# A routed feed-forward layer after sparse attention: the gates' chain moved in every engine's order, put into other PSUM banks, and its ranking written with one difference and a table of ties

### Which function is being tuned?

```python
x = layernorm(x + attn(x))        # 16 heads of 8; each query sees the 64 best-scored keys of its past
logits = xt @ gate_w.T            # xt: tokens x 128, eight experts
scores = softmax(logits, axis=1)
top_scores, sel = top_k(scores, 2)          # on a tie the lower expert wins
# each chosen expert e gets xe = xt * score:
h = silu(xe @ w1[e]) * (xe @ w3[e]);  out += h @ w2[e]
# and a shared expert (w1s, w2s, w3s) takes every token unscaled
x = layernorm(x + out)
```

### Which lines change?

- Unit 0's transposed x1 and transposed gates now use `bank_kv[0]`, its logits `bank_kv[1]` (free after the last candidates), instead of `bank_m`. Unit 1 keeps `bank_m`.
- Unit 0: TensorE transposes x1 in turn 13 (was 12), computes logits at the end of turn 13 (was early in 13), transposes the gates in turn 15 (was 14). VectorE does the attention maxima of a turn ahead of the gates' work, and the whole gates' chain in turn 14 (it was spread over 13 and 14). ScalarE's pieces move to turns 13, 14 and 15.
- Unit 1: VectorE ranks in step 3, right behind the shift, and weighs in step 4; TensorE transposes and ScalarE copies the gates in step 4 (was 5).
- The ranking works on the exponentials, not on the normalised scores. Of the 128x256 operations, equal, times a table, greater, add, reduce (five) become subtract, greater than a table (-1e-37 below the diagonal, 0 elsewhere), reduce (three). The multiplication by 1/sum comes last, on the chosen ones.

```diff
@@ -83,7 +83,8 @@
         "slot": np.broadcast_to(P - 1 - np.arange(KEEP), (P, KEEP)),
 
         "times": np.where(np.arange(QB)[None, :] == r, KEEP - np.arange(QB)[None, :], 1),
-        "lower8": np.broadcast_to(np.tril(np.ones((EXPERTS, EXPERTS)), -1).reshape(1, -1), (P, EXPERTS ** 2)),
+
+        "tie_at": np.broadcast_to(-1e-37 * np.tril(np.ones((EXPERTS, EXPERTS)), -1).reshape(1, -1), (P, EXPERTS ** 2)),
         "head": (r % SLOTS == np.arange(SLOTS)[None, :]),
     }
     return np.concatenate([np.asarray(t[n], np.float32).reshape(P, w) for n, w in CONST_PARTS], axis=1)
@@ -179,9 +180,9 @@
         lexp = sb("lexp", [P, UT, EXPERTS])
         lsum = sb("lsum", [P, UT])
         linv = sb("linv", [P, UT])
-        score = sb("score", [P, UT, EXPERTS])
+        picked = sb("picked", [P, UT, EXPERTS])
+        ahead_by = sb("ahead_by", [P, UT, EXPERTS, EXPERTS])
         better = sb("better", [P, UT, EXPERTS, EXPERTS])
-        equal = sb("equal", [P, UT, EXPERTS, EXPERTS])
         rank8 = sb("rank8", [P, UT, EXPERTS])
         gate = sb("gate", [P, UT, EXPERTS])
         gate_rows = sb("gate_rows", [EXPERTS, UTOK])
@@ -309,6 +310,12 @@
 
         def mask_of(s, k):
             return mask0[:] if k == 0 else mask[:, s, k - 1, :]
+
+        def turned_bank(u):
+            return bank_kv[0] if u == 0 else bank_m
+
+        def logit_bank(u):
+            return bank_kv[1] if u == 0 else bank_m
 
         def banks_of(n):
 
@@ -629,22 +636,30 @@
 
             def turn_x1(u):
                 pe.wait_ge(x1_ready, u + 1)
-                use_bank_m(x1t_ready, u + 1)
+                if u == 0:
+                    pe.wait_ge(mask_ready, nth(0, NCAND))
+                else:
+                    use_bank_m(x1t_ready, u + 1)
                 for t in range(UT):
-                    last = pe.transpose(bank_m[:, t * P:(t + 1) * P], x1[:, u, t, :], ident)
+                    last = pe.transpose(turned_bank(u)[:, t * P:(t + 1) * P], x1[:, u, t, :], ident)
                 last.then_inc(x1t_done, 1)
 
             def gate_logits(u):
-                use_bank_m(lsub_ready, u + 1)
+                if u == 0:
+                    pe.wait_ge(x1t_ready, u + 1)
+                    pe.wait_ge(mask_ready, nth(SEQS - 1, NCAND))
+                else:
+                    use_bank_m(lsub_ready, u + 1)
                 for t in range(UT):
-                    last = mm(bank_m[:, EXPERTS * t:EXPERTS * (t + 1)], x1t[:, u, t * P:(t + 1) * P], gate_w[:])
+                    last = mm(logit_bank(u)[:, EXPERTS * t:EXPERTS * (t + 1)], x1t[:, u, t * P:(t + 1) * P], gate_w[:])
                 last.then_inc(logit_done, 1)
 
             def turn_gates(u):
                 pe.wait_ge(gate_ready, u + 1)
-                use_bank_m(gate_rows_ready, u + 1)
+                if u:
+                    use_bank_m(gate_rows_ready, u + 1)
                 for t in range(UT):
-                    last = pe.transpose(bank_m[0:EXPERTS, t * P:(t + 1) * P], gate[:, t, :], ident)
+                    last = pe.transpose(turned_bank(u)[0:EXPERTS, t * P:(t + 1) * P], gate[:, t, :], ident)
                 last.then_inc(gatet_done, 1)
 
             def up(n):
@@ -669,7 +684,7 @@
                 pe.wait_ge(hid_ready, n + 1)
                 if e == 0:
 
-                    pe.wait_ge(mask_ready, nth(SEQS - 1, NCAND))
+                    pe.wait_ge(gate_rows_ready, 1)
                     pe.wait_ge(kt_lo_ready, nth(SEQS - 1, NCAND))
                 for t in range(UT):
                     last = mm(bank_kv[u][:, t * C:(t + 1) * C], hid[:, n % 2, t * P:(t + 1) * P], w2_sb[:, ORDER[e], :],
@@ -701,25 +716,25 @@
                     logits(i if i < TURNS else None, i - 1 if i else None, between)
                 if i == 0:
                     queries(1)
-                if i == 13:
-                    gate_logits(0)
                 if 1 <= i <= TURNS:
                     subtract_maxima(i - 1)
 
                 if i >= 4 and turn_of(i - 4)[1] % 2 == 1:
                     project_out(turn_of(i - 4)[0], turn_of(i - 4)[1] // 2)
-                if i == 14:
-                    turn_gates(0)
                 if i == 0:
                     turn(1, 1)
                 if i < TURNS and k + 2 <= NCAND:
                     project(s, k + 2)
                 if i == TURNS:
                     up(0)
+                if i == 13:
+                    turn_x1(0)
+                if i == 15:
+                    turn_gates(0)
                 if i >= 2:
                     values(i - 2)
-                if i == 12:
-                    turn_x1(0)
+                if i == 13:
+                    gate_logits(0)
             project_out(0, TILES - 1)
             project_out(1, TILES - 1)
             up(1)
@@ -731,7 +746,7 @@
                     turn_x1(1)
                 if n == 2:
                     gate_logits(1)
-                if n == 5:
+                if n == 4:
                     turn_gates(1)
 
         @block.scalar
@@ -787,7 +802,7 @@
                 act.wait_ge(x1t_done, u + 1)
 
                 act.wait_ge(kv_done, nth(SEQS - 1, NCAND))
-                act.activation(x1t[:, u], bank_m[:], ACT.Copy).then_inc(x1t_ready, 1)
+                act.activation(x1t[:, u], turned_bank(u)[:], ACT.Copy).then_inc(x1t_ready, 1)
 
             def exp_gates(u):
                 act.wait_ge(lsub_ready, u + 1)
@@ -797,7 +812,7 @@
                 act.wait_ge(gatet_done, u + 1)
 
                 wait(act, gate_out, 16 * u)
-                act.activation(gate_rows[:], bank_m[0:EXPERTS, :], ACT.Copy).then_inc(gate_rows_ready, 1)
+                act.activation(gate_rows[:], turned_bank(u)[0:EXPERTS, :], ACT.Copy).then_inc(gate_rows_ready, 1)
 
             def upper_x(n):
 
@@ -828,8 +843,6 @@
             for i in range(TURNS + 1):
                 if 1 <= i and turn_of(i - 1)[1] + 2 <= NCAND:
                     keys(turn_of(i - 1)[0], turn_of(i - 1)[1] + 2)
-                if i == 13:
-                    copy_x1t(0)
                 if i < TURNS and turn_of(i)[1] < NCAND:
                     masks(turn_of(i)[0], turn_of(i)[1] + 1)
                 if i == 0:
@@ -840,14 +853,16 @@
                 if i == 12:
                     norm1(0)
                 if i == 13:
+                    copy_x1t(0)
+                if i == 14:
                     exp_gates(0)
-                if i == 14:
+                if i == 15:
                     copy_gates(0)
                 if 0 <= i - W_HI_AT < len(W_PIECES):
                     w, of = W_PIECES[i - W_HI_AT]
                     act.wait_ge(weights_in, 16 * N_WEIGHTS)
                     act.activation(w_hi[:, w, of, :], w_in[:, w, of, :], ACT.Copy).then_inc(w_hi_ready, 1)
-                if i == 13:
+                if i == 14:
                     upper_x(0)
             upper_x(1)
             for n in range(N_UP):
@@ -991,10 +1006,10 @@
 
             over_e = [P, UT, EXPERTS]
             over_ee = [P, UT, EXPERTS, EXPERTS]
-            GATE_STEPS = 9
+            GATE_STEPS = 7
 
             def gates_shift(u):
-                logits = bank_m[:, 0:UT * EXPERTS].rearrange("p (t e) -> p t e", e=EXPERTS)
+                logits = logit_bank(u)[:, 0:UT * EXPERTS].rearrange("p (t e) -> p t e", e=EXPERTS)
                 dve.wait_ge(logit_done, u + 1)
                 dve.tensor_reduce(lmax[:], logits, AX_X, ALU.max).then_inc(gate_step, 1)
                 dve.wait_ge(gate_step, GATE_STEPS * u + 1)
@@ -1006,28 +1021,21 @@
                 ins.then_inc(gate_step, 1)
                 dve.wait_ge(gate_step, GATE_STEPS * u + at_)
 
-            def pairs_of_scores():
-                return score[:].unsqueeze(2).to_broadcast(over_ee), score[:].unsqueeze(3).to_broadcast(over_ee)
-
-            def gates_softmax(u):
+            def gates_rank(u):
 
                 dve.wait_ge(lexp_ready, u + 1)
-                gate_chain(u, dve.tensor_reduce(lsum[:], lexp[:], AX_X, ALU.add), 2)
-                gate_chain(u, dve.reciprocal(linv[:], lsum[:]), 3)
-                gate_chain(u, dve.tensor_tensor(score[:], lexp[:], linv[:].unsqueeze(2).to_broadcast(over_e), ALU.mult), 4)
-                other, own = pairs_of_scores()
-                gate_chain(u, dve.tensor_tensor(equal[:], other, own, ALU.is_equal), 5)
-                ee = equal[:].rearrange("p t e f -> p t (e f)")
-                gate_chain(u, dve.tensor_tensor(ee, ee, tables["lower8"].unsqueeze(1).to_broadcast(
-                    [P, UT, EXPERTS ** 2]), ALU.mult), 6)
-
-            def gates_choose(u):
-
-                other, own = pairs_of_scores()
-                gate_chain(u, dve.tensor_tensor(better[:], other, own, ALU.is_gt), 7)
-                gate_chain(u, dve.tensor_tensor(better[:], better[:], equal[:], ALU.add), 8)
-                gate_chain(u, dve.tensor_reduce(rank8[:], better[:], AX_X, ALU.add), 9)
-                dve.scalar_tensor_tensor(gate[:], rank8[:], 1.5, score[:], ALU.is_lt, ALU.mult).then_inc(gate_ready, 1)
```

(33 more changed lines are left out.)

### What did one profiled run look like?

The page is one execution under the profiler, slowest core; times in us unless marked ns, Lnnn a source line. Parts: engine busy times, 40 slices in busy tenths (PEclk is TensorE's granted clock), DMA queues, the critical chain, the costliest instruction groups (busy, mean ns, idle before and its releaser), DMA issues.

```text
span 171.3 us, 4800 instructions; the slowest of 8 cores (161.2 to 171.3 us)
## 1 busy us (share of the span) xinstructions
PE 132.1 (77%) x1950; PEld 97.8 (57%) x1950; DVE 105.2 (61%) x268; ACT 66.6 (39%) x142; POOL 90.9 (53%) x105
## 2 busy tenths in 40 slices
PE   1715749899999999996827996959949909999920
PEld 1211216567777777774725775749837808888820
DVE  7028464447779988986693645675774229559342
ACT  2501134124444555558421235179606133255200
POOL 8703504989996679987434380476600053853020
PEclk9999999999999999999995589999987995799996
DMA  6684116940000000000000494000000890002002
GB/s 156 70 203 110 29 23 118 279 131 4 4 6 6 4 0 4 6 4 4 0 4 4 154 182 161 0 4 0 0 0 4 151 312 31 2 2 61 0 0 61
DMA packets 11239, 9.81 MB, mean 57 GB/s; under 512 B 5569, under 2 KB 8386, under 8 KB 11218
## 3 DMA queue, kind: packets, MB, share of 16 engines
q1 hardware_dynamic: 10640, 9.25, 21.6%
q10 hardware_dynamic: 578, 0.26, 0.9%
HBM read 7.97 MB, written 0.56 MB: 50 GB/s over the span
## 4 chain that ended last, share of the span: by engine, by line
PE 27%; DVE 13%; issue 7%; ACT 3%; POOL 2%; POOLq 1%; DVEq 0%; ACTq 0%
PE bank_b L483 8%; PE bank_kv L483 7%; PE bank_a L483 5%; PE bank_o L483 4%; DVE probs L1040 2%; ACT x L782 2%; DVE equal L1021 1%; PE bank_m L483 1%; DVE rowmax L938 1%; PE bank_m L647 1%; DVE rden L944 1%; DVE q_hl L1034 1%; DVE equal L1019 1%; PE bank_m L634 1%; POOL xe L433 1%
## 5 line engine op out<-in xcount | busy, mean ns | idle before, releaser
L397 POOL TENSOR_TENSOR maxmask<-rowmax,mask 128x512 bf16<-128x512 f32 x32 | 32.6, 1038 | 17.5 <-PE bank_b L483 10.9
L433 POOL TENSOR_TENSOR xe<-xt_sb,gate_b 128x512 f32<-128x512 f32 x16 | 21.0, 1320 | 19.9 <-DMA gate_b<-gate_dram 14.0
L775 ACT ACTIVATE probs<-bank_b 128x512 f32<-128x512 f32 x32 | 17.5, 595 | 18.1 <-PE bank_b L483 18.1
L483 PE MATMUL bank_kv<-w_sb,probs 128*128 128x128 f32 x144 | 20.9, 293 | 3.8 <-DVE probs L1040 3.8
L938 DVE TENSOR_REDUCE rowmax<-bank_a 128x4 f32<-128x512 f32 x32 | 20.5, 681 | 5.4 <-PE bank_a L483 5.4
L483 PEld LDWEIGHTS bank_kv<-w_sb,probs 128*128 128x128 f32 x144 | 20.1, 205 | 6.5 <-DVE probs L1040 5.1
L483 PE MATMUL bank_b<-qbd_hl,kt_hi 32*128 32x256 f32 x128 | 17.9, 361 | 0.9 <-issue 0.5
L483 PE MATMUL bank_a<-q_hl,w_hi 128*128 128x512 f32 x36 | 12.8, 440 | 4.5 <-DVE q_hl L1034 4.5
L1034 DVE TENSOR_TENSOR q_hl<-xe,q_hl 128x512 fp32r<-128x512 f32 x15 | 12.0, 799 | 5.7 <-ACT q_hl L815 5.5
L483 PE MATMUL bank_kv<-wkvs_sb,xt_sb 128*64 128x257 f32 (+1 forms) x28 | 11.5, 499 | 4.4 <-DMA xt_sb<-in_x_t 4.4
L483 PE MATMUL bank_a<-mask,minus_same_bf 32*128 32x512 bf16 x64 | 14.2, 439 | 0.6 <-ACT kt_bf L766 0.6
(11 more groups left out here) (123 smaller groups left out, 295.7 us busy)
## 6 DMA issues: line engine op xcount, KB each, us to landing
gate_b<-gate_dram SPq DMA_DIRECT2D x16, 256.0 KB, 7.2
gate_b<-in_w SPq DMA_DIRECT2D x2, 576.0 KB, 5.9
qbd_hl<-q_hl SPq DMA_DIRECT2D x8, 96.0 KB, 2.1
w_sb<-in_w SPq DMA_DIRECT2D x1, 576.0 KB, 8.4
xt_sb<-in_x_t SPq DMA_DIRECT2D x2, 256.0 KB, 6.8
xn_sb<-in_x SPq DMA_DIRECT2D x2, 256.0 KB, 11.1
out_y<-xn_sb SPq DMA_DIRECT2D x4, 128.0 KB, 1.9
table<-in_consts SPq DMA_DIRECT2D x1, 482.0 KB, 9.0
```

The lines of the kernel that those rows point to most:

```text
L397: pool.tensor_tensor(maxmask[:, i % 2, g], rowmax[:, i % 2, g].unsqueeze(2).to_broadcast([P, PAIRS, P]), mask_of(s, k).unsqueeze(1).to_bro ...
L433: pool.tensor_tensor(x_of(n), x1t[:, u, :], gate_b[u][:, ORDER[e], :], ALU.mult).then_inc(xe_ready, 1)
L483: return pe.matmul(out_, lhs, rhs, start=start, stop=stop, skip_group_check=True)
L775: act.activation(probs[:, i % 2, PER_BANK * g:PER_BANK * (g + 1)].rearrange("p h q -> p (h q)"), bank_b[g][:], ACT.Exp, scale=SCALE).then_ ...
```

### How fast was the old version?

| | |
|---|---|
| time, median of 3 runs | 173.12 us (172.53 to 173.16) |
| the profiled execution | 173.09 us, span 171.3 us on the slowest core |
| spans of the eight cores | 161.2 to 171.3 us, mean granted TensorE clock 0.931 to 0.969 |
| TensorE (matmul) busy | 132.1 us, 77% |
| VectorE busy | 105.2 us, 61% |
| GpSimd busy | 90.9 us, 53% |
| ScalarE busy | 66.6 us, 39% |
| granted clock, slices 22 to 24 of 40 (90 to 103 us) | 0.5, 0.5, 0.8 of full |
| granted clock, slices 34 and 35 (141 to 150 us) | 0.5, 0.7 of full |

### Did it help?

Run time went down by 6.4%.

The changed kernel takes 162.22 us (median of 4 runs, 160.94 to 163.43) against 173.01 us before: ratio 0.9356, 95% interval 0.9279 to 0.9432, faster. The prediction was 164 us with a range of 160 to 169. The medians take every execution, the ratio and its interval leave out the slow ones, in which above all the cores of one die run longer at a lower granted clock.

A forecast was written before the change was run, and what follows sets the result against it. The prediction took the kernel to be bound by two waits for the gates, not TensorE's work; 4 us from unit 0 plus 5 us from unit 1 gave 173.1 - 9 = 164.1, so 164 us, 8 in 10 between 160 and 169.

The forecast's parts named there:

- two waits for the gates: TensorE idle 4.30 us at the end of attention (unit 0) and 4.32 us in the expert steps (unit 1).
- the 4.30 us wait largely goes: Unit 0, end of attention: maxima going first and attention turns running on largely remove TensorE's idle before the gates' transposition.
- I count 4 us: Unit 0: gain of 4 us, with the first routed expert then waiting for unit 0's broadcast.
- gates 3.7 us and rows 5 us earlier, and all of it to the end: Unit 1: gates at about 122.5 instead of 126.2 us, rows copied at about 124.5 instead of 129.65; all behind follows.
- the forecast of about 1.4 us: Unit 1, from gates to copy of the rows: about 1.4 us shorter, with TensorE transposing one step earlier.
- The wait left to TensorE: Expert steps, unit 1: TensorE's own work then leaves a wait of about 2 us.
- 4 + 5 = 9 us: Whole kernel: 4 us from unit 0 plus 5 us from unit 1, some of it doubtful, giving 164.1 us.
- The feared way to slower: Step 3's ranking delays step 4's hidden product, the earlier transposition blocks TensorE, low clock lasts longer: 174.5 us; slower 0.04.
- The predicted ranking of at most 1.40 us for the comparison: Unit 1, VectorE in step 3: the ranking's one comparison against a table takes up to 1.40 us.

### Why was the prediction right?

**The main cause.** The kernel before was set by two waits for the gates, not by TensorE's work, and the change shortens both, mostly by reordering. On the slowest core TensorE's second expert product starts 3.8 us earlier (107.16 to 103.35 us), the copy of unit 1's gate rows 9.7 us (129.65 to 119.96), TensorE's restart behind unit 1's broadcast 10.0 us (141.53 to 131.57), and the end 10.7 us. Put in one at a time, unit 1's new places gave a ratio of 0.9812 (0.9705 to 0.9919), unit 0's new places and banks 0.9845 (0.9756 to 0.9935), and the new ranking 0.9927 (0.9863 to 0.9992), against 0.9356 (0.9279 to 0.9432) for all. The medians of the runs fell by 4.6, 3.6 and 2.1 us, and by 10.8 for all. So the places carry most of it; how much comes only from having all together is not settled, since the ratios leave 2% to it and the medians next to nothing.

**Unit 0: "the 4.30 us wait largely goes", "I count 4 us".** The number is right, in part by luck. It was right that the wait goes (1.10 us of idle time is left), that the gates come at about the same time (ready at 90.04 us instead of 89.64, the transposition 1.1 us earlier), and that the first routed expert then waits for the broadcast. But the first expert product gained 7.05 us, not 4. Only 3.0 us of them are the idle time that was counted. 3.0 us are the same matmuls running at the full clock instead of the low one, and 1.1 us come from waits of the turns ahead; the prediction gave a size to neither. Then 3.2 us were given back: VectorE stood 3.38 us waiting for the second expert's input. So 3.8 us arrive at the second expert product because what was left out and what was given back nearly cancel. In the median of the cores the two products gain 5.2 and 3.9 us. With the last normalisation put ahead of VectorE's wait the kernel took 161.6 us, no measurable difference. It is the landing that decides: on each of the changed kernel's eight cores the second expert product follows the broadcast's landing, 5.4 to 8.7 us behind the copy of the rows, at the same distance within 0.25 us.

**Why the order on VectorE mattered.** Put back ahead of the maxima, the gates come about 1.2 us earlier and the kernel takes 166.26 us, 4.0 us more (ratio to before 0.9645, 0.9579 to 0.9712): VectorE then waits 2.47 us for exponentials and does the gates while the maxima that release TensorE's next logits lie undone, and TensorE idles 3.48 us. The prediction named this cause.

**What it left out.** It gave the banks no part. With unit 0 back in the shared bank the changed kernel took 165.34 us, 3.1 us more (ratio to before 0.9645, 0.9530 to 0.9761): the transposition waits for a residual that VectorE does only after the gates and the next maxima. The row of the kernel before had said it: the 4.30 us ended on `z`, the residual in `bank_m`, and not on `gate`, which had ended at 89.64 us. So the last 1.5 us of that wait were the bank's. The prediction put all of it down to the ranking.

**Unit 1: gates 3.7 us and rows 5 us earlier, and all of it to the end.** Right, a little small. Less the 3.7 us of its earlier start, the gates came 3.2 us earlier, where 3.7 were forecast, and the rows 6.0, where 5 were. The step from the gates to the copy was the larger one: it shrank by 2.8 us (3.45 to 0.70), twice the forecast of about 1.4 us, because the transposition no longer stands behind a product of eight matmuls that started late and ran 1.90 us at the low clock. Unchanged, as said, was what lies behind them: 8.4 us from the copy to the first scaled input (8.7 before) and 3.2 us from there to TensorE. The wait left to TensorE was put at about 2 us and is 1.76.

**The sum.** 4 + 5 = 9 us was predicted. It was 3.7 + 6.0 us up to the rows, 0.3 us in the broadcast, and 0.7 us behind TensorE's restart, where the kernel before ran its first products at a low clock (six matmuls in 2.9 us, 1.6 now). The changed kernel's span on the slowest core is 10.7 us shorter, so the forecast of 9 us was a little small.

**The feared way to slower.** The ranking does stand in front of step 4's hidden product and holds it: VectorE starts it at 117.20 us although ScalarE's input was ready at 117.11, so by about 0.1 us here. With unit 1's places alone and the old ranking, of which two large operations then stand in front of that product, VectorE still waited for ScalarE there, and the kernel was faster than before (167.97 against 172.56 us).

**Operations that meet GpSimd.** The predicted ranking of at most 1.40 us for the comparison came out at 0.43 us, but the subtraction took 0.95 and the choice 0.81 us. Both ran while GpSimd worked and ended within 0.3 us of it (GpSimd's ended at 115.91 and 118.99 us, theirs at 116.18 and 119.04); alone they take 0.39 and 0.19 us in a run with the same ranking. The Trainium skill, page "SBUF — State Buffer", section "Who interferes with whom", says that a VectorE instruction with two SBUF inputs contends with a GpSimd instruction that reads SBUF, and that a VectorE instruction with at most one SBUF input outside the two-port modes does not. This case's trace agrees: the hidden product, with one input in PSUM, takes 0.65 to 0.69 us in all 144 cases on the eight cores, also in the midst of GpSimd's work (0.67 us at 108.37 us, GpSimd at work from 107.15 to 109.67). The splits of the expert inputs, with two inputs in SBUF, take 0.69 us alone and 1.03 us beside it (at 111.81 and 109.19 us).

### What carries over to other kernels?

When a short side chain shares an in-order engine with the main loop, ask which of the two releases the busiest engine sooner: put the operation that frees the next main step first, and let the side result come when its reader really needs it. Read the name that ended an idle time literally; a wait that ended on another result in the same PSUM bank is a bank conflict, and moving the side chain to a bank that has fallen free was worth about 3 us here. Look behind each gain for what is then waited for: 3.2 of 7.05 us went back into a broadcast that did not start much sooner.

### What did the runs show of the hardware?

The low clock moves with the idle time, but the length of one wait does not tell whether it comes. The changed kernel's slowest core idles 3.58 us ahead of 102.90 us and is granted 0.50 (1.2 GHz) between 103 and 107.6 us, so two matmuls of 128x512 take 1.20 us instead of 0.70. The kernel before idled 4.32 us ahead of 141.53 us and was granted 0.50 from 141 to 146, and 0.50 from 91 to 99 us behind its 4.30 us. Shorter waits brought it too: 2.44 us ahead of 126.85 us in the kernel before (0.50 from 128 to 130), and 2.06 us ahead of 92.59 us with unit 0 in the shared bank (0.66 from 92.5 to 97). And 1.76 us did both: ahead of 131.57 us the changed kernel keeps 1.00 (2.4 GHz) from 131 to 136, but with the last normalisation moved forward (its slowest core) 1.76 us ahead of 102.46 us are followed by 0.50 from 104 to 106. There two more waits, of 0.94 and 0.52 us, lie shortly ahead; whether they decide it was not tested. Nor does a busy engine always have the full clock: core 5 of the changed kernel was granted 0.63 between 30 and 38 us, with TensorE busy for 6.7 of the 8 us.

What the low clock costs TensorE: behind the wait of 4.30 us the kernel before needed 3.0 us more for the same matmuls (9.94 against 6.92 us), and behind the wait of 4.32 us 2.0 us more for the first expert step (4.25 against 2.27 us). Not all of that reaches the end: behind that restart the changed kernel gains only 0.7 us more.

The same eight broadcasts of 256 KB out of a buffer of 16 KB land after very different times on different cores. From the start of the row copy to the first scaled input of unit 1 it takes 5.3 to 5.7 us on five cores of the changed kernel and 8.2 to 8.4 us on the other three, in one execution of one program. In the kernel before it takes 5.4 to 8.7 us, with values in between (6.9 and 7.7). On core 1 (8.4 us) the instruction issue begins 2.15 us after the copy, and so it does on core 3 (5.3 us), so the difference lies in the transfers. GB/s in 40 slices of one window that ends behind the transfers, core 1 and then core 3:

```profile
GB/s 0 0 0 0 0 0 0 0 0 0 0 0 16 16 0 0 0 57 164 127 29 0 41 152 209 340 410 401 283 287 332 410 406 389 156 4 0 0 0 33
```

```profile
GB/s 0 0 0 0 0 0 0 0 0 0 33 0 0 49 188 213 332 348 307 250 254 197 242 283 303 356 373 266 168 66 0 0 0 0 0 0 0 0 0 0
```

The slices are 0.5 us long. Core 1 starts, falls back to almost nothing for about 1.5 us, and only then runs at 200 to 400 GB/s; core 3 climbs at once. Since all cores do the same work, this weighs on the metric: the three slow landings of the changed kernel belong to its three longest spans (160.6, 158.7, 158.7 us). What decides on which core it happens is open; no run was made for it.
